# Queries projected once for all heads, router logits from the turned normed rows, ranks from per-tile sums

### Which function is being tuned?

```python
x = x + L0_xattn(layernorm(x), ctx, ctx, Wq, bq, Wk, bk, Wv, bv, Wo, bo, mask, pad)  # 16 heads of 8, 77 keys
x = x + L0_ffn(layernorm(x), router_w, w_gate, w_up, w_down)   # 8 experts of 512, the best 2 of each row
x = x + L1_xattn(layernorm(x), ctx, ctx, ...)                  # one head
x = x + L1_ffn(layernorm(x), ...)                              # dense, with gated LoRA

# L0_ffn: logits = xf @ router_w.T ; scores = softmax(logits) ; top 2, divided by their sum
#         h = silu(xf @ wg) * (xf @ wu) ; acc = acc + w[:, None] * (h @ wd)
```

### Which lines change?

The queries of all heads are projected in one product of 128 columns; ScalarE and VectorE take its two row halves apart. The x part of the logits comes from the turned normed rows (T_hi, T_lo), times the standard deviation; the output part comes as eight more columns of the output projection, whose result now lies in T1 and T0. The constant of the bias is added in pick. Ranks are made from one product of tile sums with a table. The first picks come in batch 2. The products of expert tiles 0 and 1 lie between the last weighings and the turning of the last output, and down runs three tiles behind instead of two in the first nine; in them ScalarE copies the results instead of VectorE.

```diff
-T0_USES = [("x", 0), ("x", 1), ("v", 1), ("x", 2), ("r", 0), ("x", 3), ("o", 0), ("r", 1), ("o", 1), ("r", 2), ("r", 3), ("o", 2)]
-T1_USES = ([("flags", 0), ("shift", 0), ("v", 1), ("v", 2), ("v", 3), ("shift", 1), ("centre", 0), ("through", 0), ("lx", 0)]
-           + [("lo", 0), ("wo", 0), ("lx", 1), ("shift", 2), ("lo", 1), ("wo", 1), ("lx", 2), ("shift", 3)]
-           + [("rank", 0), ("lx", 3), ("lo", 2), ("wo", 2), ("inverse", 0)]
-           + [("o", 3), ("lo", 3), ("rank", 1), ("wo", 3), ("inverse", 1)])
+T0_USES = ([("x", 0), ("x", 1), ("v", 1), ("x", 2), ("o", 0), ("wo", 0), ("x", 3), ("o", 1), ("wo", 1), ("o", 2), ("wo", 2)])
+T1_USES = ([("flags", 0), ("lx", 0), ("shift", 0), ("lx", 1), ("v", 1), ("v", 2), ("v", 3), ("shift", 1), ("lx", 2)]
+           + [("centre", 0), ("through", 0), ("wo", 0), ("shift", 2), ("lx", 3), ("wo", 1), ("shift", 3)]
+           + [("sums", 0), ("rank", 0), ("wo", 2), ("inverse", 0)]
+           + [("o", 3), ("lo", 3), ("sums", 1), ("rank", 1), ("wo", 3), ("inverse", 1)])
...
-R_AT, LX_AT = {(0, 9): 0, (1, 6): 1, (2, 6): 2, (3, 1): 3}, {(1, 2): 0, (1, 7): 1, (2, 7): 2, (3, 3): 3}
-
-X_AT, NORM_AT = {(0, 7): 2, (1, 2): 3}, {(0, 5): 2, (0, 9): 3}
+X_AT, NORM_AT = {(0, 7): 2, (1, 6): 3}, {(0, 5): 2, (0, 9): 3}
 PIECE_STEPS = (1, 4, 6)
 PIECES_AT = ((0, 1, 2), (3, 4, 5), (6, 7), ())
-RANK_AT, WHERE_AT, INVERSE_AT = 2, 5, 7
+SLOTS_AT, WHERE_AT, INVERSE_AT = 2, 3, 6
...
+            sp_eng.dma_start(pl[:, RT0:RT0 + E], plain[:, RT0:RT0 + E]).then_inc(route_in, 16)
...
             def queries_hi(b):
 
+                job = a_job("queries", b, 0)
+                act.wait_ge(a_filled, job + 1)
                 for n in range(2):
-                    job = a_job("queries", b, n)
-                    act.wait_ge(a_filled, job + 1)
-                    act.activation(QA[:, b % 2, n, :], ringA[job % 2][:, :], ACT.Identity,
-                                   bias=pl[:, BQ + n:BQ + n + 1]).then_inc(a_hi, 1)
+                    rows_ = slice(P // 2 * n, P // 2 * (n + 1))
+                    act.activation(QA[rows_, b % 2, n, :], ringA[job % 2][rows_, :], ACT.Identity,
+                                   bias=pl[rows_, BQ + n:BQ + n + 1]).then_inc(a_hi, 1)
...
+                    if (b, c) == (1, 0):
+                        act.wait_ge(t1_filled, t1("centre", 0) + 1)
+                        act.activation(wo_back, T1[:, P:2 * P], ACT.Copy)
+                        act.activation(bo_turned, T1[:, 2 * P:3 * P], ACT.Copy)
+                        act.activation(central[:, 0, :], T1[:, 0:E], ACT.Copy).then_inc(t1_freed, 1)
+                    if (b, c) == (1, 1):
+                        act.wait_ge(t1_filled, t1("through", 0) + 1)
+                        act.activation(central[:, 1, :], T1[:, E:2 * E], ACT.Copy)
+                        act.activation(pl[:, RT0:RT0 + E], T1[:, 0:E], ACT.Copy).then_inc(t1_freed, 1)
+                    if c == 8 and b + 1 < B:
+                        shift_in(b + 1)
+                    if b >= 1 and c == (9, 7)[b // (B - 1)]:
...
-                    if (b, c) in R_AT:
-                        turned("r", R_AT[b, c])
...
-            act.activation(early_use[:, 0:1], pl[0:1, IDN:IDN + 1], ACT.Silu)
...
+            def result(k):
+
+                act.wait_ge(y_filled, k + 1)
+                if k >= SLOTS:
+                    act.wait_ge(scattered[k % SLOTS], 16 * (k // SLOTS))
+                act.activation(Y[:, k % SLOTS, :], accs[k % 2][:, 0:D], ACT.Copy).then_inc(y_copied, 1)
+
             xt_high(0, 0)
-            step(0, 0)
+            act.activation(early_use[:, 0:1], pl[0:1, IDN:IDN + 1], ACT.Silu)
+            silu(0, 0)
+            xt_high(0, 1)
+            silu(0, 1)
+            xt_high(0, 2)
             act.wait_ge(t1_filled, t1("o", B - 1) + 1)
             act.activation(TF[:, 0, :], T1[:, :], ACT.Copy).then_inc(t1_freed, 1)
-            for k in range(1, NORM_STEP + 1):
-                step(0, k)
+            silu(0, 2)
...
+                job = a_job("queries", b, 0)
                 for n in range(2):
-                    job = a_job("queries", b, n)
-                    rows_ = slice(P // 2 * (1 - n), P // 2 * (2 - n))
+                    rows_, across = (slice(P // 2 * u, P // 2 * (u + 1)) for u in (n, 1 - n))
                     dve.wait_ge(a_hi, 2 * b + n + 1)
-                    dve.scalar_tensor_tensor(out=QA[rows_, b % 2, n, :], in0=ringA[job % 2][rows_, :],
-                                             scalar=pl[rows_, BQ + n:BQ + n + 1], in1=QA[rows_, b % 2, n, :].bitcast(F32),
-                                             op0=ALU.add, op1=ALU.subtract).then_inc(a_freed, 1)
+                    ins = dve.scalar_tensor_tensor(out=QA[across, b % 2, n, :], in0=ringA[job % 2][rows_, :],
+                                                   scalar=pl[rows_, BQ + n:BQ + n + 1],
+                                                   in1=QA[rows_, b % 2, n, :].bitcast(F32), op0=ALU.add, op1=ALU.subtract)
+                ins.then_inc(a_freed, 1)
...
+            def logits_x(b):
+
+                dve.wait_ge(ln_rstd, b + 1)
+                dve.reciprocal(std[:, :], rstd[:, b, :]).then_inc(std_done, 1)
+                dve.wait_ge(std_done, b + 1)
+                dve.wait_ge(t1_filled, t1("lx", b) + 1)
+                dve.tensor_tensor(L[:, b * TB:(b + 1) * TB, :], T1[:, 0:TB * E].rearrange("p (t e) -> p t e", e=E),
+                                  spread(std[:, :], 2, E), ALU.mult).then_inc(t1_freed, 1)
...
             def add_attention(b):
-                here = X[:, b * TB:(b + 1) * TB, :]
-                dve.wait_ge(t1_filled, t1("wo", b) + 1)
-                dve.wait_ge(pool_x, b + 1)
-                dve.wait_ge(t0_filled, t0("r", b) + 1)
+
+                for n, (bank_, done, use) in enumerate(((T1, t1_freed, t1("wo", b)), (T0, t0_copied, t0("wo", b)))):
+                    tiles_ = slice(b * TB + 2 * n, b * TB + 2 * n + 2)
+                    both = bank_[:, 0:2 * (D + E)].rearrange("p (t j) -> p t j", t=2)
+                    dve.wait_ge((t1_filled, t0_filled)[n], use + 1)
+                    if n == 0:
+                        dve.wait_ge(t1_freed, t1("lx", b) + 1)
+                        dve.wait_ge(pool_x, b + 1)
+                    dve.tensor_tensor(L[:, tiles_, :], L[:, tiles_, :], both[:, :, D:], ALU.add)
+                    dve.tensor_tensor(X[:, tiles_, :], X[:, tiles_, :], both[:, :, 0:D], ALU.add).then_inc(done, 1)
+                dve.wait_ge(t1_freed, t1("wo", b) + 1)
+                dve.wait_ge(t0_copied, t0("wo", b) + 1)
+                norm_stats(B + b)
+
+            def add_last():
...
-            def take_logits(kind, b):
-
-                here, part = L[:, b * TB:(b + 1) * TB, :], T1[:, 0:TB * E].rearrange("p (t e) -> p t e", e=E)
-                dve.wait_ge(t1_filled, t1(kind, b) + 1)
-                if kind == "lx":
-                    dve.tensor_copy(here, part).then_inc(t1_freed, 1)
-                else:
-                    dve.wait_ge(t1_freed, t1("lx", b) + 1)
-                    dve.tensor_tensor(here, here, part, ALU.add).then_inc(t1_freed, 1)
+                dve.wait_ge(t1_freed, t1("wo", B - 1) + 1)
+                norm_stats(2 * B - 1)
+
+            def take_logits():
+
+                here, part = L[:, (B - 1) * TB:, :], T1[:, 0:TB * E].rearrange("p (t e) -> p t e", e=E)
+                dve.wait_ge(t1_filled, t1("lo", B - 1) + 1)
+                dve.wait_ge(t1_freed, t1("lx", B - 1) + 1)
+                dve.tensor_tensor(here, here, part, ALU.add).then_inc(t1_freed, 1)
+                dve.wait_ge(t1_freed, t1("lo", B - 1) + 1)
+
+            def take_sums(g):
+
+                last = (g + 1) * NA * E
+                dve.wait_ge(t1_filled, t1("sums", g) + 1)
+                dve.tensor_copy(sums[0:last, :], T1[0:last, 0:P]).then_inc(t1_freed, 1)
...
             def pick(g, k):
 
                 here = slice(g * NA, (g + 1) * NA)
                 falling = spread(pl[:, WDS:WDS + E], 1, NA)
-                dve.wait_ge(t1_freed, t1("lo", 2 * g + 1) + 1)
+                if k == 0:
+                    dve.wait_ge(t1_freed, t1("through", 0) + 1)
+                    if g == 0:
+                        dve.wait_ge(t1_freed, t1("wo", 1) + 1)
+                        dve.wait_ge(t0_copied, t0("wo", 1) + 1)
+                    then(dve.tensor_tensor(L[:, here, :], L[:, here, :], spread(central[:, 1, :], 1, NA), ALU.add))
...
+                        own_expert = above[:, NT * E:]
+                        then(dve.tensor_reduce(own_expert, ident.rearrange("p (t e) -> p e t", e=E), AX_X, ALU.max))
+                        dve.tensor_tensor(above[:, 0:NT * E].rearrange("p (t e) -> p t e", e=E),
+                                          tab[:, UT:UT + P].rearrange("p (t e) -> p t e", e=E), spread(own_expert, 1, NT),
+                                          ALU.mult).then_inc(above_done, 1)
+                    if (b, c) == (2, 7):
```

(256 more changed lines are left out.)

49 lines of the change are left out of this document (20 added, 29 removed).

### What did one profiled run look like?

How to read it: one execution, slowest core, us unless ns; L and a number is a source line. 1 busy time by engine, 2 the same in 40 slices (tenths; PEclk the granted TensorE clock), 3 DMA queues, 4 the chain that set the end, 5 groups by cost and what they waited for, 6 DMA issues and landing times. The chain is left out here.

```text
span 351.0 us, 5911 instructions
## 1 busy us (share of the span) xinstructions
PE 292.9 (83%) x1860; PEld 245.1 (70%) x1861; DVE 193.2 (55%) x660; ACT 149.5 (43%) x313; POOL 158.6 (45%) x179
## 2 busy tenths in 40 slices
PE   1598898989899999998889799999999940685594
PEld 1465676868688887887777488888888840374483
DVE  4875676736255466436874334444444427978743
ACT  3422455533543531443372255555554530695411
POOL 5670139825425000341461776666666334706600
PEclk9958998999899986968999999999999985698666
DMA  6930002530300300010020111111112118000013
GB/s 158 289 134 0 2 0 81 169 113 0 90 3 1 92 0 2 25 51 8 15 70 9 52 47 45 45 45 50 47 44 42 26 32 239 0 2 1 2 30 90
DMA packets 21035, 18.88 MB, mean 54 GB/s; under 512 B 2280, under 2 KB 17384, under 8 KB 21013
## 3 DMA queue, kind: packets, MB, share of 16 engines
q1 hardware_dynamic: 18516, 13.48, 13.4%
q0 software_dynamic: 2496, 5.12, 5.5%
HBM read 13.94 MB, written 4.65 MB: 53 GB/s over the span
## 5 line engine op out<-in xcount | busy, mean ns | idle before, releaser
L512 POOL DMA_INDIRECT expert_rows<-sb_work,sb_didx x39 | 38.4, 985 | 36.0 <-DVE sb_work L1183 34.0
L1176 DVE TENSOR_TENSOR sb_work<-sb_work,ps_B 128x512 f32<-128x512 f32 x39 | 26.8, 687 | 42.6 <-PE ps_B L1339 30.6
L505 POOL DMA_INDIRECT sb_work<-normed_rows,sb_gidx x39 | 37.7, 966 | 23.7 <-PE ps_T L1548 9.4
L616 ACT ACTIVATE sb_probs<-ps_B 124x512 f32<-124x512 f32 (+1 forms) x40 | 23.9, 596 | 50.7 <-PE ps_B L1429 50.5
L878 DVE TENSOR_REDUCE sb_negmax<-ps_A 128x4 f32<-128x308 f32 x64 | 28.5, 473 | 26.9 <-PE ps_A L1397 26.4
L1442 PEld LDWEIGHTS ps_acc<-sb_vblk,sb_probs 124*128 124x128 f32 (+1 forms) x320 | 41.8, 199 | 1.6 <-issue 0.3
L698 ACT ACTIVATE sb_work<-ps_A 128x512 f32<-128x512 f32 x39 | 23.4, 599 | 45.4 <-PE ps_A L1339 45.4
L1566 PE MATMUL ps_acc<-sb_down_w,sb_TF 128*128 x312 | 41.3, 276 | 0.0
L1442 PE MATMUL ps_acc<-sb_vblk,sb_probs 124*128 124x27 f32 (+1 forms) x320 | 40.7, 269 | 0.1
L1566 PEld LDWEIGHTS ps_acc<-sb_down_w,sb_TF 128*128 128x128 f32 x312 | 37.9, 192 | 0.1
L434 POOL TENSOR_SCALAR sb_offset<-sb_mv 128x4 f32<-128x4 f32 x13 | 3.2, 244 | 69.9 <-DVE sb_mv L810 69.6
(11 more groups left out here) (297 smaller groups left out, 652.7 us busy)
## 6 DMA issues: line engine op xcount, KB each, us to landing
sb_work<-in_w_gate SPq DMA_DIRECT2D x8, 256.0 KB, 5.8
sb_work<-in_w_up SPq DMA_DIRECT2D x8, 256.0 KB, 3.0
sb_down_w<-in_w_down SPq DMA_DIRECT2D x8, 256.0 KB, 3.6
sb_work<-expert_rows SPq DMA_DIRECT2D x8, 256.0 KB, 4.6
sb_X<-in_x SPq DMA_DIRECT2D x4, 256.0 KB, 5.3
normed_rows<-sb_XN SPq DMA_DIRECT2D x4, 256.0 KB, 2.4
out<-sb_X SPq DMA_DIRECT2D x4, 256.0 KB, 2.3
sb_work<-normed_rows,sb_gidx POOLq DMA_INDIRECT x39, 2.6
```

What stands on the lines that cost most here:

```text
L505: pool.indirect_dma_start(out=G[:, n, :], out_offset=None, in_=normed_d[0:TOK // 2, :] if s < EARLY else normed_d, in_offset=bass.Indirect ...
L512: pool.indirect_dma_start(out=expert_d, out_offset=bass.IndirectOffsetOnAxis(ap=didx[:, s:s + 1], axis=0), in_=Y[:, n, :], in_offset=None) ...
L616: act.activation(probs[0:rows_of(c), n % 3, :], ringB[n % 2][0:rows_of(c), :], ACT.Exp, scale=DK ** -0.5).then_inc(exp_done, 1)
L1176: dve.tensor_tensor(HH[:, u, :], SG[:, u, :], ringB[u][:, :], ALU.mult).then_inc(h_done, 1)
```

### How long did it take before?

| | |
|---|---|
| median of 3 runs | 351.27 us (351.13 to 353.4) |
| profiled execution: its own time, its span | 352.84 us, 351.0 us |
| TensorE busy, matmul / weight load | 292.9 us / 245.1 us |
| VectorE, ScalarE, GpSimd busy | 193.2, 149.5, 158.6 us |
| mean granted clock of TensorE | 0.895 |

### What did the forecast say?

The prediction took TensorE to bound the attention stage. From 351.3 us it took 10.5 us off in the attention and 1.5 in the expert steps, and added 1 at the start: 340.3 us, range 333 to 347.

### What happened to the run time?

Run time went up by 2.6%.

| | before | changed |
|---|---|---|
| median | 351.20 us (350.21 to 353.40) | 357.38 us (355.81 to 359.17) |
| ratio | | 1.026 (95% interval 1.019 to 1.032) |
| profiled execution: its own time, its span | 352.84 us, 351.0 us | 357.01 us, 355.2 us |
| mean granted clock of TensorE | 0.895 | 0.864 |
| TensorE busy, instructions | 292.9 us, 1860 | 295.1 us, 1785 |

What follows compares the result with a forecast made beforehand.

Steps and rivals of the forecast that it cites:

- 10.5 us off in the attention: Attention and just behind it: about 16.5 us of TensorE work removed, 5 and about 1 added, net 10.5 us less.
- 1.5 us off in the expert steps: First expert steps: running one tile deeper, with result copies on ScalarE, takes 1.5 of 5.5 us of gate-product waits.
- 1 us on at the start: Start: the small weight transfer ahead of the masks and extra logits before batch 0 cost about 1 us.
- a matmul taken away there is worth nearly its own length: Attention stage: TensorE, busy 19.72 of 20 us, sets the pace, so removed matmuls save nearly their length; other engines have room.
- the query projections of three batches: Attention: three batches cost 10.3 us, half goes; with batch 0 and less some overlap, 5 us saved.
- the transposes of x: Attention: the transposes of x plus bias go whole, saving 2.9 us.
- the two sets of thin products: Attention logits, 8.6 us: the x half goes (4.3), three of four of the output half ride on the projection (3.2).
- the new thin products: Attention: 48 added thin matmuls of normed rows, 6.4 us at 134 ns each, taken as 5 as some fall into a wait.
- the ranks: Rank matmuls: some 46 small ones worth about 1.7 us, of which about 1.2 us goes.
- The path named for the other side: Before the second group's gathers: VectorE's slot chain comes late, TensorE idles and falls to its lower clock, giving 353 us.

### Why was the prediction wrong?

The prediction was 340.3 us: 10.5 us off in the attention, 1.5 us off in the expert steps and 1 us on at the start, from 351.3 us. Measured were 357.38 us against 351.20.

- **The main cause of the measured outcome is the granted clock.** In the changed kernel TensorE's clock stood at half (0.50, that is 1.2 of 2.4 GHz) from 68 to 88 us and from 129 to 149 us. Behind the start, where both kernels stood at half clock for some time, the kernel before had three short falls between 56 and 129 us, of 3 to 4 us each, and longer ones of about 7 us only from 134 us on. With twelve dense matmuls of 512 columns put into one wait of 2.67 us, just ahead of the first stretch, and nothing else changed, the clock was 1.00 from 60 to 90 us and the time 344.63 us instead of 357.38; with 48 matmuls of 8 columns in that wait it was 356.48 us and the clock fell. Against the kernel before, run beside each, the ratios were 1.026 (the changed kernel), 0.981 and 1.015. Batch 1 (queries of batch 2 to those of batch 3) took 38.24 us in the changed kernel and 29.46 us with the dense fill, so the first stretch with its wait cost 8.8 us. The kernel before took 32.86 us there: this is the larger of the two places at which the changed kernel lost against it (5.38 us; the other is the start, 4.15 us). By the page "TensorE: Matmul & The Clock Gate" of the Trainium skill, section "What's actually happening", the low clock is the default and activity releases it. The falls behind waits agree with that (2.67 us here; 1.51 us at 56.2 us in the kernel before).

- **The step of the prediction that failed is "a matmul taken away there is worth nearly its own length".** It held the clock of all other work fixed, and so put the largest term at nothing. From 20 to 160 us the mean granted clock was 0.89 before and 0.81 in the changed kernel; since it is either full or half, that is about 31 and 53 us at half clock, and 22 us more at half clock are worth up to 11 us (an estimate from these two windows). The step was also too large in its own terms. It took busy times of groups of rows, in which matmuls in flight overlap: the query projections of three batches are 10.3 us by those, but 6.9 us by their starts in the timeline. And it took them at the clock of the trace, where those of batch 3 and most of those of batch 2 ran at half clock. At full clock, by starts in the timeline before: the second half of a query projection 3 x 0.23 = 0.7 us a batch, the transposes of x 0.44, the two sets of thin products 0.81 each, together 2.8 us a batch; the new thin products take about 1.3 us a batch. That leaves some 1.5 us a batch, about 6 in all, and some 1.2 for the ranks: about 7 us, where the prediction had 10.5 net.

- **What set the first fall off was a wait for a bank.** The new logit products of the next batch were put into T1 ahead of another user of T1, and VectorE gave the bank back 2.67 us after they were done. With only their place changed, behind the small products, that wait was gone, and the trace had a clock of 1.00 from 60 to 90 us and a time of 342.62 us. The median of its four runs, 347.06 us, is less certain: they went from 339.42 to 354.58.

- **The second stretch of low clock** isn't explained down to its trigger. It was absent or short in traces with and without matmuls added to batch 3. Against the kernel before it cost little, since that one has falls of its own there: from the queries of batch 3 to the first gate product it took 57.89 us, against 59.07 before. Ahead of it TensorE waited 0.85 us for VectorE at 127.8 us. With the dense fill in batch 1 the same work of batch 3 was done in the same order, with the same wait of 0.85 us (at 118.6 us), and the clock stayed at 1.00 until about 143 us; so neither this wait nor this order is enough. Batch 3 has no row maxima and no query projections, and the change took its transposes of x away too; that this makes it prone to fall was argued from the traces, not shown.

- **The start was mis-sized.** The prediction gave it 1 us. The new products of batch 0 waited 4.98 us for the same bank and took 2.6 us at half clock, and the first row maxima came 4.15 us later than before. With these products alone moved behind the fourth job of row maxima, that came at 17.30 us instead of 20.99, and the median was 350.63 us; in that trace the second low stretch was short as well, so the 6.8 us are not the start alone. The term was thought of as a small transfer and a little work; it was a place in the order of one bank.

- **The 1.5 us expected from running one expert tile deeper did not come.** The waits for the low part of the turned rows were 5.5 us before and 5.3 after, and 5.1 to 5.4 us in the traces of all six variants. The stretch from the first gate product to the first of the second group fell from 44.01 to 41.57 us, but its granted clock rose from 0.90 to 1.00, and 0.10 x 44 us is more than that gain.

- **The path named for the other side** (the VectorE chain for the second group's slots comes late, TensorE idles and its clock falls) wasn't it: the second group began 5.08 us later, less than the first group's 7.52. That TensorE can idle and fall to its lower clock was in that sentence, at the wrong place and without a row for it, although the page before already had falls in it (6, 9, 6 in slices 16 to 18 of the clock row).

What is right: at a like clock the change is worth something. Runs at like mean clocks show it, as far as a mean can. With the dense fill they were 342.20 us at 0.940, 342.94 at 0.920, 347.01 at 0.912 and 346.32 at 0.902; the kernel before had 345.07 at 0.935, 349.25 at 0.926, 348.50 at 0.910 and 354.74 at 0.901. The changed kernel took 357.01 us at 0.864, the kernel before 361.68 at 0.865. So at a like clock it is 1.5 to 8 us less, where the prediction had 11. How much the kernel before would gain from a fill of its own wasn't tried, so the 0.981 of the dense fill is no measure of the change alone.

### What carries over to other kernels?

Where a stage is bound by TensorE, look at what a change does to the granted clock before adding up the lengths of what it removes: read the clock row over the stretch, and price the removed work at full clock and by the distance of its starts. A short product placed into a bank ahead of another user costs what its reader's queue costs, so read what the reading engine has ahead of it, and place thin products where the next user of the bank comes late. If a wait can't be removed, try filling it with dense matmuls into a free bank: here 12 of them in one wait made the kernel 12.7 us faster, while twelve more in batch 3, together with the later thin products of batch 0, added nothing to that (345.13 us against 344.63).

### What did the runs show that was not expected?

- A wait of 2.67 us was followed by 20 us at half clock (68 to 88 us), in which TensorE was busy 19.66 of 20 us. Being busy did not bring the clock back soon. In the kernel before, the falls near 59 and 93 us ended after 3 to 4 us, behind six query matmuls of 512 columns each; in the changed kernel those are three, and stand ahead of the wait. That the six ended the falls was read from the order, not tested, and the fall near 124 us in the kernel before was as short without query matmuls.
- The clock fell without any long wait, too. In the kernel before, two falls have no wait over 0.3 us in the 10 us ahead of them; each comes at a place where sixteen weighings (27 columns each) stand in a row. That these set the falls off is not shown. The windows, and the weighings ahead of the first:

```profile
110.00:123.00 13.00, 12.72 (x96) 11.08 (x96) 7.33 (x27) 5.70 (x11) 2.05 (x5) 1.00 0.23 62
123.00:127.00 4.00, 4.00 (x17) 3.04 (x17) 2.93 (x13) 1.31 (x3) 0.00 (x0) 0.59 0.00 0
141.00:151.00 10.00, 10.00 (x89) 9.09 (x89) 3.54 (x17) 5.75 (x12) 4.83 (x7) 1.00 0.15 39
151.00:158.00 7.00, 6.93 (x24) 5.43 (x23) 2.88 (x9) 1.90 (x6) 2.83 (x3) 0.51 0.15 40
```

```profile
121.75 1.86 PE L1442 MATMUL ps_acc<-sb_vblk,sb_probs 124*128 124x27 f32 x16
```

- 48 bfloat16 matmuls of 8 columns took 1.35 us, 28 ns each, and the clock fell behind them and the 1.47 us of idle time that was left; with 12 of 512 columns it did not. The products of the logits (8 columns, split parts, 128 x 128 weights) were 110 ns apart at full clock and 210 ns at half. They differ from the 48 in their type and in having other weights each time, and which of the two makes them slower was not tested.
- The same program had mean granted clocks from 0.865 to 0.935 and times from 361.7 to 345.1 us (the kernel before, in the two sets of runs beside the experiments). Small shifts in time may decide between several outcomes; that was not tested by itself.
